# Linear-recurrence cell in a fused block: queries taken by TensorE from transposed states, decayed states kept in SBUF

## The diff under test

- `times_q`, the query rows in DRAM and their broadcast loads, and TensorE's identity sums are gone. For each batch of four steps TensorE transposes four 128 x 128 states into a PSUM bank (`turn`), ScalarE copies them to SBUF in two copies of 128 x 256 (`turned_copy`), and TensorE multiplies them by block-placed queries (`ask`). ScalarE copies the wanted quarter of the answers (`take`, four for each half tile) and places the queries with a mask (`place_queries`, four for each tile).
- All decayed states are written to SBUF; the two heads of a half are now interleaved element by element, so that the dot products and the decays read with a stride of two.
- The gate product moves from the slot ahead of `outer` of half 0 to behind `outer` of half 1; silu runs two steps ahead of it in the steady tiles, in even steps, and the turned copies stand in odd steps. The slot tables of the other background work are shifted by a few slots.

```diff
--- before.py
+++ after.py
-FIRST_GATE, GATE_EVERY = 44, 2
+FIRST_GATE, GATE_EVERY = 40, 2
...
+BATCH = 4
+NBATCH = STEPS // BATCH
+PER_HALF = NBATCH // 2
+
+
+def turn_at(b):
+
+    return 2 * (BATCH * b + BATCH + 1)
+
+
+def copies_at(b):
+
+    return 2 * (BATCH * b + BATCH + 3), 2 * (BATCH * b + BATCH + 5)
+
+
+def ask_at(b):
+
+    return 2 * (BATCH * b + BATCH + 7)
+
+
+TAKES = ((82, 84, 85, 86), (18, 20, 21, 22))
+CELL_SILU, CELL_PRODUCT, CELL_MATMUL, CELL_SUM = (88, 24), (95, 27), 28, 29
+SUMS_AFTER = 39
...
+QUERIES_PE, QUERIES_ACT = 112, (118, 121, 122, 125)
...
-        QB = sb("QB", [P, STEPS, G, N])
-        SR = sb("SR", [P, RING, G, W1])
+        KB = sb("KB", [P, STEPS, WS])
+        QBLK = sb("QBLK", [P, 2, STEPS, G, 4])
+        ST = sb("ST", [P, 2, BATCH, P])
+        SR = sb("SR", [P, RING, WS])
+        MASK = sb("MASK", [P, 2])
...
-        WT = sb("WT", [P, G, N])
-        QS1 = sb("QS1", [P, 2, N])
-        UU = sb("UU", [P, G, N])
-        PQ = sb("PQ", [P, 2, N, HALF, G])
+        WT = sb("WT", [P, 2, N, 2])
+        QS = sb("QS", [P, 2, N, 2])
+        UU = sb("UU", [P, 2, N, 2])
+        SQ = sb("SQ", [P, STEPS, G])
...
-        qs_ps = ps("qs_ps")
-        cell_ps = ps("cell_ps")
+        turned_ps = ps("turned_ps")
+        asked_ps = ps("asked_ps")
...
+        def rows_of(tile, i, h):
+            return tile[:, i, 66 * h:66 * h + 66].rearrange("p (j g) -> p g j", g=2)
+
+        def half_of(tile, i, h):
+            return tile[:, i, 2 + 64 * h:66 + 64 * h]
...
-            def row_sums(j, first, steps, part=0, parts=1):
-
-                if part == 0:
-                    pe.wait_ge(pq_done, j * STEPS + first + steps)
-                    if j > 0:
-                        pe.wait_ge(x2_done, j)
-                    if j > 0 or first > 0:
-                        pe.wait_ge(co_done, 2 * j + (first > 0))
-                for c in range(part * N // parts, (part + 1) * N // parts):
-                    ins = pe.matmul(cell_ps[:, G * first:G * (first + steps)],
-                                    IDENT[:], PQ[:, first // HALF, c, first % HALF:first % HALF + steps, :],
-                                    start=(c == 0), stop=(c == N - 1))
-                if part == parts - 1:
-                    ins.then_inc(sq_done if steps == HALF else third_quarter_summed, 1)
+            def queries(k):
+
+                pe.wait_ge(pd, (k + 1) * PD)
+                for c in range(4):
+                    ins = pe.matmul(kq_ps[:, P * c:P * c + P], WQ[:, c, :], XP[:], start=True, stop=True)
+                ins.then_inc(queries_up, 1)
+
+            def turn(j, b):
+
+                if j + b > 0:
+                    pe.wait_ge(turned_copied, 2 * (j * NBATCH + b))
+                pe.wait_ge(s_done, j * 2 * STEPS + 2 * BATCH * (b + 1) + 2)
+                for i in range(BATCH):
+                    ins = pe.transpose(turned_ps[:, P * i:P * i + P], SR[:, (b * BATCH + i) % RING, 2:130], IDENT[:])
+                ins.then_inc(turned, 1)
+
+            def ask(j, b):
+
+                if b == 0:
+                    pe.wait_ge(queries_placed, G * (j + 1))
+                if b % PER_HALF == 0 and j + b > 0:
+                    pe.wait_ge(sq_taken, 4 * (2 * j + b // PER_HALF))
+                pe.wait_ge(turned_copied, 2 * (j * NBATCH + b + 1))
+                for i in range(BATCH):
+                    t = b * BATCH + i
+                    ins = pe.matmul(asked_ps[:, 16 * (t % HALF):16 * (t % HALF) + 16], ST[:, b % 2, i, :],
+                                    QBLK[:, j % 2, t, :, :], start=True, stop=True)
+                ins.then_inc(asked, 1)
...
-                            if 2 * gate_at(p, e) == 2 * STEPS * k + slot:
+                            if 2 * gate_at(p, e) + 1 == 2 * STEPS * k + slot:
...
+            def take(j, half, s):
+
+                act.wait_ge(asked, j * NBATCH + PER_HALF * (half + 1))
+                if j > 0 and s == 0:
+                    act.wait_ge(co_done, 2 * (j - 1) + half + 1)
+                rows = slice(N * s, N * s + N)
+                act.copy(SQ[rows, HALF * half:HALF * half + HALF, :],
+                         asked_ps[rows, :].rearrange("p (t g s) -> p t g s", g=G, s=4)[:, :, :, s]).then_inc(sq_taken, 1)
 
             def cell_silu(j, half):
-                act.wait_ge(sq_done, 2 * j + half + 1)
-                act.activation(SQS[:, HALF * half:HALF * half + HALF, :].rearrange("p t g -> p (t g)"),
-                               cell_ps[:, P * half:P * half + P], ACT.Silu).then_inc(osilu_done, 1)
+                act.wait_ge(sq_taken, 4 * (2 * j + half + 1))
+                act.activation(SQS[:, HALF * half:HALF * half + HALF, :], SQ[:, HALF * half:HALF * half + HALF, :],
+                               ACT.Silu).then_inc(osilu_done, 1)
+
+            def turned_copy(j, b, half):
+                act.wait_ge(turned, j * NBATCH + b + 1)
+                if half == 0 and j * NBATCH + b >= 2:
+                    act.wait_ge(asked, j * NBATCH + b - 1)
+                act.copy(ST[:, b % 2, 2 * half:2 * half + 2, :].rearrange("p i m -> p (i m)"),
+                         turned_ps[:, 256 * half:256 * half + 256]).then_inc(turned_copied, 1)
+
+            def place_queries(j, g):
+
+                act.wait_ge(queries_up, j + 1)
+                if j >= 2:
+                    act.wait_ge(asked, (j - 1) * NBATCH)
+                else:
+                    act.wait_ge(query_blocks_cleared, 1)
+                    act.wait_ge(mask_built, 1)
+                b, rows = g // 2, slice(STEPS * (g // 2), STEPS * (g // 2) + STEPS)
+                act.activation(QBLK[rows, j % 2, :, g, :],
+                               kq_ps[rows, :].rearrange("p (s b t) -> p t s b", b=B, t=STEPS)[:, :, :, b], ACT.Identity,
+                               scale=MASK[rows, g % 2:g % 2 + 1]).then_inc(queries_placed, 1)
...
-                beta = BN[j % 2]
                 if hh == 0:
                     act.wait_ge(s_done, j * 2 * STEPS + 2 * t + h + 1)
-                g = 2 * h + hh
-                ins = act.activation(QS[h][:, hh, :], SR[:, (t - 1) % RING, g, 0:N], ACT.Identity,
-                                     scale=beta[:, hh, h, t:t + 1])
+                ins = act.activation(QS[:, h, :, hh], half_of(SR, (t - 1) % RING, h).rearrange("p (j g) -> p g j", g=2)[:, hh, :], ACT.Identity,
+                                     scale=BN[j % 2][:, hh, h, t:t + 1])
                 if hh == 1:
-                    ins.then_inc(bs_done, 1)
+                    ins.then_inc(decayed_done[h], 1)
 
             def new_state(j, t, h):
                 act.wait_ge(u_done, j * 2 * STEPS + 2 * t + h + 1)
-                act.activation(SR[:, t % RING, g_of(h), 0:N], UU[:, g_of(h), :], ACT.Tanh).then_inc(s_done, 1)
+                act.activation(half_of(SR, t % RING, h), UU[:, h, :, :].rearrange("p j g -> p (j g)"), ACT.Tanh).then_inc(s_done, 1)
...
-                for g in (2 * h, 2 * h + 1):
-                    ins = dve.tensor_tensor_reduce(PR[:, g, :], SR[:, (t - 1) % RING, g, :], KB[:, t, g, :], 1.0, 0.0,
-                                                   ALU.mult, ALU.add, DEL[:, g:g + 1])
+                for hh in range(2):
+                    g = 2 * h + hh
+                    ins = dve.tensor_tensor_reduce(PR[:, g, :], rows_of(SR, (t - 1) % RING, h)[:, hh, :], rows_of(KB, t, h)[:, hh, :],
+                                                   1.0, 0.0, ALU.mult, ALU.add, DEL[:, g:g + 1])
                 ins.then_inc(delta_done, 1)
 
             def outer(j, t, h):
                 dve.wait_ge(delta_done, n_of(j, t, h))
-                dve.tensor_tensor(WT[:, g_of(h), :], KB[:, t, g_of(h), 0:N],
-                                  DEL[:, g_of(h)].unsqueeze(2).to_broadcast([P, 2, N]), ALU.mult).then_inc(outer_done, 1)
+                dve.tensor_tensor(WT[:, h, :, :], half_of(KB, t, h).rearrange("p (j g) -> p j g", g=2),
+                                  DEL[:, 2 * h:2 * h + 2].unsqueeze(1).to_broadcast([P, N, 2]), ALU.mult).then_inc(outer_done, 1)
 
             def add(j, t, h):
                 dve.wait_ge(outer_done, n_of(j, t, h))
-                dve.wait_ge(bs_done, n_of(j, t, h))
-                dve.tensor_tensor(UU[:, g_of(h), :], QS[h], WT[:, g_of(h), :], ALU.subtract).then_inc(u_done, 1)
-
-            def times_q(j, t):
-                if t in STARTS:
-                    dve.wait_ge(qb_in[STARTS.index(t)], 64 * (j + 1))
-                if t % HALF == 0 and (not isinstance(j, int) or j >= 1):
-                    dve.wait_ge(sq_done, 2 * (j - 1) + t // HALF + 1)
-                dve.wait_ge(s_done, n_of(j, t, 1) + 2)
-                dve.tensor_tensor(PQ[:, t // HALF, :, t % HALF, :].rearrange("p n g -> p g n"), SR[:, t % RING, :, 0:N], QB[:, t, :, :], ALU.mult).then_inc(pq_done, 1)
-
-            def last_row_sums(j):
-
-                quarter = 3 * STEPS // 4
-                dve.wait_ge(pq_done, (j + 1) * STEPS)
```

(106 more changed lines are left out.)

93 lines of the change are left out of this document (42 added, 51 removed).

## The program it belongs to

```python
xp = silu(x @ W_in.T)                      # k, v, q, beta are projections of xp
def step(S, inp):                          # S: [batch, head, 32, 32]
    k, v, q, beta = inp
    kn = k / (norm(k) + 1e-06)
    delta = v - einsum('bhij,bhj->bhi', S, kn)
    S = tanh(beta[..., None] * S + delta[..., None] * kn[..., None, :])
    Sq = einsum('bhij,bhj->bhi', S, q)
    return S, Sq * silu(Sq)
x = x + 0.5 * ffn(layernorm(x)); x = x + cell(layernorm(x)); x = x + 0.5 * ffn(layernorm(x))
# ffn: shared expert + top 8 of 64 experts, here computed for all experts with gate weights
```

## The kernel as it stood

| | |
|---|---|
| median of 3 runs | 1635.13 us (1633.56 to 1635.73) |
| profiled execution | 1634.09 us, span 1632.3 us |
| VectorE busy | 1542.7 us (95%), 14445 instructions |
| ScalarE busy | 1522.7 us (93%), 7187 instructions |
| TensorE busy | 1166.0 us (71%), 7132 matmuls |
| DMA queues' share of 16 engines | 41.8% |

### Its profile

One profiled execution on the slowest core, in us unless ns is written; L12 is line 12 of the kernel. 1 busy time (PEld: TensorE's weight loads), 2 busy tenths in 40 slices (PEclk: granted clock), 3 DMA queues, 4 the chain that ended last, 5 costly groups with the idle time before them and its releaser, 6 DMA issues.

```text
span 1632.3 us, 39678 instructions
## 1 busy us (share of the span) xinstructions
PE 1166.0 (71%) x7132; PEld 1011.1 (62%) x7132; DVE 1542.7 (95%) x14445; ACT 1522.7 (93%) x7187; POOL 49.5 (3%) x59
## 2 busy tenths in 40 slices
PE   6576667777667777667777766777776777766686
PEld 6475556666556666556666655666665666656576
DVE  4699999999999999999999999999999999999993
ACT  3699999999999999999999999999999999999992
POOL 0000000000000000000000000000000000000000
PEclk9577699999999999999999999999999999997797
DMA  5634519072450906336090632709154180824500
GB/s 129 140 78 92 128 27 193 5 160 58 95 127 16 206 4 150 68 77 144 10 207 10 134 85 57 165 5 194 28 111 107 36 186 4 175 44 103 119 2 5
DMA packets 84975, 150.32 MB, mean 92 GB/s; under 512 B 55088, under 2 KB 64240, under 8 KB 72432
## 3 DMA queue, kind: packets, MB, share of 16 engines
q1 hardware_dynamic: 84720, 147.77, 41.8%
HBM read 142.41 MB, written 5.31 MB: 90 GB/s over the span
## 4 chain that ended last, share of the span: by engine, by line
DVE 56%; ACT 25%; issue 13%; PE 5%; SPq 1%; DMA 0%; POOL 0%; DVEq 0%; POOLq 0%; ACTq 0%
DVE PR L847 14%; DVE UU L859 12%; DVE WT L853 10%; ACT QS L606 7%; ACT SR L613 7%; DVE HG L806 7%; ACT qs_ps L606 6%; DVE PQ L867 4%; DVE DEL L847 4%; ACT HS L537 2%; PE acc_ps L428 1%; DVE xn L702 1%; PE up L396 1%; PE up L403 1%; SPq L316 0%
## 5 line engine op out<-in xcount | busy, mean ns | idle before, releaser
L396 PE MATMUL up<-XT,WU 128*128 128x256 f32 (+1 forms) x1152 | 367.4, 403 | 394.2 <-DVE HG L806 388.7
L847 DVE CUSTOM_DVE_ANT_0 PR<-SR,KB 128x33 f32<-128x33 f32 x4096 | 619.5, 189 | 14.6 <-ACT KB L596 5.6
L606 ACT ACTIVATE qs_ps<-SR,BN 128x32 f32<-128x32 f32 x2048 | 574.9, 281 | 8.9
L613 ACT ACTIVATE SR<-UU 128x64 f32<-128x64 f32 x2048 | 513.8, 251 | 27.9 <-DVE UU L859 11.7
L606 ACT ACTIVATE QS<-SR,BN 128x32 f32<-128x32 f32 x2048 | 532.5, 308 | 0.0
L396 PEld LDWEIGHTS up<-XT,WU 128*128 128x128 f32 x1152 | 183.5, 200 | 474.3 <-DVE HG L806 467.7
L853 DVE TENSOR_TENSOR WT<-KB,DEL 128x64 f32<-128x64 f32 x2048 | 444.3, 217 | 6.7
L867 DVE TENSOR_TENSOR PQ<-SR,QB 128x128 f32<-128x128 f32 x1024 | 383.7, 375 | 0.6 <-ACT SR L613 0.3
L428 PE MATMUL acc_ps<-WD,HG 128*128 128x128 f32 x2048 | 341.5, 283 | 13.6 <-DVE HG L806 13.5
L428 PEld LDWEIGHTS acc_ps<-WD,HG 128*128 128x128 f32 x2048 | 317.5, 197 | 41.3 <-DVE HG L806 20.5
L847 DVE DVE_READ_ACCUMULATOR2_ANT DEL<- 128x1 f32 x4096 | 339.6, 83 | 1.4 <-issue 0.4
(11 more groups left out here) (96 smaller groups left out, 532.6 us busy)
## 6 DMA issues: line engine op xcount, KB each, us to landing
KB<-key_rows SPq DMA_DIRECT2D x192, 264.0 KB, 14.7
QB<-query_rows SPq DMA_DIRECT2D x192, 256.0 KB, 17.6
KB<-key_rows SPq DMA_DIRECT2D x64, 198.0 KB, 3.8
QB<-query_rows SPq DMA_DIRECT2D x64, 192.0 KB, 5.6
KB<-key_rows SPq DMA_DIRECT2D x64, 66.0 KB, 2.2
QB<-query_rows SPq DMA_DIRECT2D x64, 64.0 KB, 2.1
key_rows<-KT SPq DMA_DIRECT2D x64, 33.0 KB, 2.3
WU<-in_w_up SPq DMA_DIRECT2D x4, 512.0 KB, 6.8
```

Source lines behind the costliest of these rows:

```text
L396: ins = pe.matmul(to[:, cols], WU[:, e, :, :], XT[p % 2][:, both, :], start=True, stop=True)
L606: ins = act.activation(QS[h][:, hh, :], SR[:, (t - 1) % RING, g, 0:N], ACT.Identity, scale=beta[:, hh, h, t:t + 1])
L613: act.activation(SR[:, t % RING, g_of(h), 0:N], UU[:, g_of(h), :], ACT.Tanh).then_inc(s_done, 1)
L847: ins = dve.tensor_tensor_reduce(PR[:, g, :], SR[:, (t - 1) % RING, g, :], KB[:, t, g, :], 1.0, 0.0, ALU.mult, ALU.add, DEL[:, g:g + 1])
```

## A guess before measuring

A VectorE and ScalarE loop sets the pace, with ScalarE left without room: 91 to 92, 5.5 and 2.3 us make 99 to 100 us a tile against 96, plus 48 to 64 us, taken as 30: 1665 us, 8 in 10 between 1612 and 1698.

## Measured

Change in run time: +9.9%.

The changed kernel took 1797.9 us (median of 4, 1797.3 to 1798.5) against 1635.4 us before: ratio 1.0993, 95% interval 1.0979 to 1.1006. It is 162 us slower; the forecast was 30 us slower, with 1698 us as the upper bound.

What follows compares the result with a forecast made beforehand.

Steps and rivals of the forecast that it cites:

- The loop before: VectorE and ScalarE loop in steady tiles: 1.53 us a step with a gate product, 1.35 us without, 2.88 us a pair.
- The query product gives little back: Taking the 0.38 us query product off VectorE returns little, since the step without a gate is held by the tanh loop.
- The gate moves into free room, 0.18 us a pair: Gate product moves into the room the query product leaves on VectorE; its 0.18 us a pair goes, at most 5.8 us a tile.
- 64 steps at 1.42 to 1.44 us: After the change each step of a tile holds a silu or turned copy on ScalarE: 91 to 92 us a tile.
- moving half 0's decays to SBUF: Half 0's decayed states go to SBUF on ScalarE: latency changes, their issue hardly.
- Small operations at 0.21 us each: Other ScalarE operations at full price, estimated 0.21 us each; eight takes and four placements less one copy: 2.3 us a tile.
- The old small operations at 5.5 us a tile: Some 26 ScalarE operations a tile already there before, now at full price because no step has slack: 5.5 us.
- The sum again: Steps plus old and new small operations: 99 to 100 us a tile against 96; over 16 tiles plus 48 to 64 us.
- The discount: Plus 30 us taken instead of 48 to 64, since some small operations hide in waits and the tail loses little.

## Looking back

### Why the prediction was wrong, and where

**The main cause.** The change adds 704 operations to ScalarE (512 copies of transposed states, 128 takes of answers, 64 placements of queries), which answers for half of a loop that is one step long. Without all of them and without TensorE's waits for them, with everything else as changed, the kernel took 1641.7 us instead of 1797.9: they are 156 of the 162 us by which it is slower. The direction and the mechanism (ScalarE pays, steps lose their slack) were forecast; the size was not, 30 us against 162 us, and the range ended at 1698 us.

**The loop before: nearly right.** A step with a gate product at 1.53 us and one without at 1.35 us were read from VectorE's timeline. Over the whole kernel, ScalarE's timeline, read from one tanh of half 0 to the next, has 1.530 us for steps with a silu and 1.418 us (median 1.39) for steps with no other ScalarE operation.

**The query product gives little back: right.** VectorE lost 1024 products of 0.38 us, and without copies, takes and placements, that is with the same ScalarE load as before, the kernel still took 1641.7 us against 1635.4.

**The gate moves into free room, 0.18 us a pair: too high.** Put back to its old place, the gate product made the changed kernel 25 us slower, about 0.05 us for each of 512 pairs. Steps with a silu alone went from 1.52 to 1.46 us (medians) with the change, but they stay at 1.46 us with the gate product in its old place, which then lengthens the steps with a copy. So their gain is not the new place's: before, the gate product held up the end of the step that the silu stood in, and now a copy, not a silu, stands in the step that it would hold up.

**64 steps at 1.42 to 1.44 us: too low.** This was read from one step that held a 128x256 copy and whose first decayed states still went to PSUM. After the change the steps with one operation take 1.488 us in the mean and 1.46 us in the median. The prediction also said that moving half 0's decays to SBUF changes their latency and hardly their issue, and put it at nothing. The issue did stay at 0.21 us from start to start, but the latency counted: done alone in the kernel before, the move costs 6.6 us, and it costs 0.03 us in a step with a copy, in which ScalarE is never without work (1.416 to 1.447 us). The change makes nearly every step one of that kind. The trace has these 0.03 us between the last decay and half 0's tanh, whose starts are 0.21 us apart before and 0.25 us in the changed kernel. Sixty-four times 0.05 us is over 3 us a tile, some 50 us in all. Putting half 0's decays back into PSUM in the changed kernel was not run.

**Small operations at 0.21 us each: the worst miss.** Twelve new ones a tile were to cost 2.5 us. Without the 192 takes and placements the changed kernel took 1696.5 us, 101 us less: 6.3 us a tile, 0.53 us each. Three things are in this price.
- 128 of them begin at another partition than 0 (96 takes at partition 32, 64 or 96, 32 placements at 64). Such an operation does not overlap with its neighbours. With all of them from partition 0, the kernel took 1742.6 us: 55 us of the 101. In the traces a take started 0.28 us behind a tanh of 0.26 us instead of 0.16, and the operation behind it 0.28 us later instead of 0.15. The Trainium skill, page "VectorE: DVE Perf Modes", section "Two Vector instructions with no wait between them", describes for VectorE, in a model, that an instruction that reads or writes from another quadrant (group of 32 partitions) than the last one that read or wrote the same memory starts only when every earlier one has finished. The traces here show such waiting on ScalarE.
- They stand in steps that already hold a silu or a copy, where the slack is used up. One step in each half tile held a silu, a placing of v and two takes, and lasted 2.37 us; with takes from partition 0 it lasted 1.84 us.
- ScalarE waits longer for the cell's output on TensorE: 11.0 us, against 2.1 us before and 3.8 us with all takes and placements from partition 0, so part of this lies in the 55 us too. That late takes make that output late is likely but not shown: with the copies on VectorE and the same takes it was 5.7 us.

**The old small operations at 5.5 us a tile: about right.** Before, 34 of 405 stood in a step with a silu, and many had no cost that could be seen (a step with a copy of the transposed input 1.409 us, one of the gates 1.416, with nothing 1.418). After the change the turned copies hold the other steps, and the slot tables put 352 of 390 beside the silu: medians from 1.54 us with a placing of v to 1.86 us, and over 2 us for two kinds. With takes and placements out, the steps with two or more operations exceed the single ones by 82 us, 5.1 us a tile, some of it silu and copy in one step. Even without the copies most of them stayed beside the silu, and so leaving the copies out gave back 82 us only.

**The sum again.** Sixty-four steps at 1.479 us (the steps with one operation, without takes and placements) are 94.7 us, the old small operations 5.1 us, the new ones 6.3 us: 106.1 us a tile. The trace has 105.8 us; the prediction had 99 to 100 us.

**The discount: wrong way.** The prediction's sum said 48 to 64 us and it took 30, since some of the small operations would hide in waits. They did not: ScalarE was without work for 110 us before and for 113 us after (span less busy time), so on balance none of the added work went into idle time.

**The limit is the loop, not ScalarE's throughput.** With the 512 copies moved to VectorE, which was idle for 16% of the span, the kernel took 1795.9 us, the same as with them on ScalarE, and ScalarE was without work for 165 us. There the copy stood ahead of the subtraction of half 1 and delayed half 1's tanh; on ScalarE it stands ahead of that tanh itself. A step with nothing but the copy took 1.59 us with it on VectorE and 1.50 us with it on ScalarE; what the steps with a copy and more gained was lost there. Within a step ScalarE's own pace still counts: a decayed state lasts 316 ns in the mean, and the next starts 0.21 us after it. The Trainium skill, page "ScalarE: Activation LUTs", section "What ACT_TABLE_LOAD costs", has an activation with one pointer operand at about 280 ns + 0.833 ns per element with some 93 ns of overlap, by which, as an estimate, a decayed state of 32 elements takes 0.31 us and the next can start after 0.21 us. The trace agrees.

**Open.** Whether the copies would cost little in another order, behind half 1's tanh on ScalarE or behind half 1's subtraction on VectorE, was not tried. Of the 55 us that starting from partition 0 gave back, some 33 us are seen as lost overlap and 7 us as the wait for the cell's output; the rest is not traced. The kernels without copies, without takes and placements, and without all three were each run once.

### What to carry to other kernels

In a recurrence that two engines share, count free places per step and not busy shares: after this change the first background operation of a step cost 0.12 us (1.34 to 1.46 us, medians) and the second 0.27 us in the median (1.73 us), from 0.08 us for a small placing of v to 0.35 us for a take behind a copy, and there were about 100 operations for the 64 steps of a tile, where there had been 58. Before an engine's operation is exchanged for others on the engine beside it, list for each step what will stand in it, waits for the third engine included. Work moved off the busiest engine helps only if it does not end up ahead of the loop's next link on the other.

### What the hardware showed

- ScalarE: an operation that begins at partition 32, 64 or 96 between operations that begin at partition 0 neither overlaps the one ahead nor lets the one behind overlap it. A 32x128 copy of 0.26 us then takes 0.56 us from the start of the one ahead to the start of the one behind, and 0.31 us if it begins at partition 0 (0.28 + 0.28 against 0.16 + 0.15, medians of 31). With 128 such operations moved to partition 0 the kernel was 55 us faster.
- The dot products of VectorE with a stride of two elements took as long as the dense ones: 190 ns (4096 of them) against 189 ns.
- A decayed state of 32 elements takes 281 ns into PSUM and 308 to 316 ns into SBUF, with the same 0.21 us from start to start. With those of half 0 in SBUF, half 0's tanh started 0.25 us behind the last decay where it had started 0.21 us behind it, in steps in which ScalarE was never without work.
